# Modulation products turned round, the first joined to the loading stage, and input and context loaded in parts

**Profile.** The page is one execution under the profiler, slowest core; times in us unless marked ns, Lnnn a source line. Parts: engine busy times, 40 slices in busy tenths (PEclk is TensorE's granted clock), DMA queues, the critical chain, the costliest instruction groups (busy, mean ns, idle before and its releaser), DMA issues. The chain is left out here.

```text
span 4354.4 us, 84485 instructions
## 1 busy us (share of the span) xinstructions
PE 4080.7 (94%) x32618; PEld 1615.1 (37%) x32618; DVE 3222.0 (74%) x4710; ACT 3073.6 (71%) x5269; POOL 171.9 (4%) x230
## 2 busy tenths in 40 slices
PE   6899999999998999998899998979999997999989
PEld 3233336545563222224333334632222233333346
DVE  6899974431036999997699995169999976999960
ACT  2899991211114999996599995139999974999961
POOL 1000000000002000000200000020000002000000
PEclk9999998999998999999999999989999998999999
DMA  2000000010001000000100001010000000000000
GB/s 69 12 20 16 16 21 26 1 57 0 0 8 21 18 14 17 18 13 9 22 17 16 19 13 36 1 28 16 14 18 18 13 9 18 19 17 16 16 22 20
DMA packets 87677, 78.62 MB, mean 18 GB/s; under 512 B 42516, under 2 KB 75749, under 8 KB 87276
## 3 DMA queue, kind: packets, MB, share of 16 engines
q1 hardware_dynamic: 86316, 72.12, 7.1%
q10 hardware_dynamic: 960, 1.10, 0.2%
HBM read 27.30 MB, written 2.10 MB: 7 GB/s over the span
## 5 line engine op out<-in xcount | busy, mean ns | idle before, releaser
L728 ACT ACTIVATE L3sat_p<-L3sat_s,L3sat_alpha 128x512 f32<-128x512 f32 x1024 | 613.2, 691 | 21.2 <-PE L3sat_s L642 20.9
L728 ACT ACTIVATE L2sat_p<-L2sat_s,L2sat_alpha 128x512 f32<-128x512 f32 x1024 | 613.2, 691 | 20.9 <-PE L2sat_s L642 20.6
L830 DVE TENSOR_REDUCE L2sat_mx<-L2sat_ring 128x2 f32<-128x1024 f32 x512 | 592.0, 1217 | 39.1 <-PE L2sat_ring L622 34.6
L830 DVE TENSOR_REDUCE L3sat_mx<-L3sat_ring 128x2 f32<-128x1024 f32 x512 | 592.0, 1218 | 36.6 <-PE L3sat_ring L622 32.1
L728 ACT ACTIVATE L2cat_p<-L2cat_s,L2cat_alpha 128x512 f32<-128x512 f32 (+1 forms) x832 | 505.6, 690 | 17.5 <-PE L2cat_s L642 12.2
L728 ACT ACTIVATE L3cat_p<-L3cat_s,L3cat_alpha 128x512 f32<-128x512 f32 (+1 forms) x832 | 505.6, 690 | 16.6 <-PE L3cat_s L642 11.4
L728 ACT ACTIVATE L0at_p<-L0at_s,L0at_alpha 128x512 f32<-128x512 f32 (+1 forms) x832 | 505.5, 690 | 15.4 <-PE L0at_s L642 10.5
L830 DVE TENSOR_REDUCE L2cat_mx<-L2cat_ring 128x2 f32<-128x802 f32 x512 | 480.1, 987 | 42.8 <-PE L2cat_ring L622 29.9
L830 DVE TENSOR_REDUCE L3cat_mx<-L3cat_ring 128x2 f32<-128x802 f32 x512 | 479.7, 986 | 42.5 <-PE L3cat_ring L622 29.7
L830 DVE TENSOR_REDUCE L0at_mx<-L0at_ring 128x2 f32<-128x802 f32 x512 | 479.8, 987 | 40.6 <-PE L0at_ring L622 27.9
L653 PE MATMUL L3sat_acc<-L3sat_p,L3sat_v 128*32 128x256 f32 x4096 | 329.0, 393 | 2.0 <-ACT L3sat_p L728 1.8
(11 more groups left out here) (509 smaller groups left out, 4952.7 us busy)
## 6 DMA issues: line engine op xcount, KB each, us to landing
L2sat_k<-L2s_part SPq DMA_DIRECT2D x93, 64.0 KB, 2.3
L3sat_k<-L3s_part SPq DMA_DIRECT2D x93, 64.0 KB, 2.3
L0at_k<-L_part SPq DMA_DIRECT2D x93, 50.0 KB, 2.2
L2cat_k<-L2c_part SPq DMA_DIRECT2D x93, 50.0 KB, 2.2
L3cat_k<-L3c_part SPq DMA_DIRECT2D x93, 50.0 KB, 2.2
L_w<-in_L_xcond_e_w SPq DMA_DIRECT2D x3, 1536.0 KB, 11.3
L0at_q<-L_part SPq DMA_DIRECT2D x189, 16.0 KB, 1.8
L2sat_q<-L2s_part SPq DMA_DIRECT2D x189, 16.0 KB, 1.8
```

The source lines that it names most:

```text
L728: nc.scalar.activation(b.p[0:rows, tile_at % PB, u, :], b.s[0:rows, unit % 3, :], ACT.Exp, scale=b.alpha[0:rows, 2:3]).then_inc(s.probs, 1)
L830: nc.vector.tensor_reduce(b.mx[:, gr.job % 2, gr.at:gr.at + gr.count], b.ring[:, gr.bank:gr.bank + gr.count, 0:WIDE], AX.X, ALU.max).then_ ...
```

**Timings so far.**

| | before |
|---|---|
| median of 3 runs | 4354.61 us |
| the profiled execution's own time | 4356.16 us |
| its span | 4354.4 us |
| mean granted TensorE clock | 0.973 |
| PE busy | 4080.7 us (94%) |
| VectorE busy | 3222.0 us (74%) |
| ScalarE busy | 3073.6 us (71%) |
| first stage and m0 | 0 to about 34.2 us |
| stage m2 | about 668 to 684 us |
| stage m3 | 2818.7 to 2833.8 us |

**Reference program.**

```python
# block L0: two matrices 256 x 512
def _ada_ln(x, c, W_ss, b_ss):
    mu = jnp.mean(x, axis=-1, keepdims=True)
    var = jnp.mean((x - mu) ** 2, axis=-1, keepdims=True)
    h = (x - mu) / jnp.sqrt(var + EPS)
    ss = jax.nn.silu(c) @ W_ss + b_ss
    scale, bias = jnp.split(ss, 2, axis=-1)
    return (1.0 + scale)[:, None, :] * h + bias[:, None, :]
...
xq = _ada_ln(x_q, t_vec, Wss_q, bss_q)          # x_q: 2048 rows
xkv = _ada_ln(x_kv, t_vec, Wss_kv, bss_kv)      # x_kv: the context, 1601 rows
...
# blocks L2 and L3: one matrix 256 x 1536 each
c_proj = jax.nn.silu(c) @ W_mod + b_mod
shift_a, scale_a, gate_a, shift_m, scale_m, gate_m = jnp.split(c_proj, 6, axis=-1)
x_norm = modulate(_ln(x), shift_a, scale_a)     # t * (1 + scale) + shift
...
x = x + gate_a[:, None] * attn_out
```

**Modification.** The first stage and the first modulation become one stage: TensorE multiplies as soon as the first modulation's matrices have landed. x comes in two parts and the context in four; the first modulation's loads are issued right after x, the context after them, the mask loads last, and the mask's two operations on VectorE come after the context statistics. In all three modulations the condition (one column) is now the stationary operand and the matrix is streamed, 512 columns at a time, so that the result is a line on one partition; lines are copied from PSUM by VectorE and ScalarE in turns, and turned into columns with matmuls of one row by a constant 1. The gates are computed between the lines and the columns.

```diff
@@ -150,29 +150,90 @@
 
 
 
-def start(nc, g, a, also):
+MOD_SEMS = ["rows_ready", "rows_dve", "rows_act", "cols_ready", "gates_ready", "mod_done"]
+
+
+def mod_tiles(ncol, gates):
+
+    n = ncol * P // BANK
+    return ([("line", [P, BANK], F32)], [("rows", [P, BANK], F32), ("cols", [P, n, BANK], F32), ("gate", [P, max(1, gates), BANK], F32)])
+
+
+def mod_pe(nc, g, pe, s, b, w, ncol, gates=(), brow=None):
+
+    n, each = ncol * P // BANK, BANK // P
+    for k in range(KC):
+        for i in range(n):
+            mm = nc.tensor.matmul(b.rows[32 * i:32 * i + 1, :], g.silu[:, k:k + 1], w[:, k, i * BANK:(i + 1) * BANK], start=(k == 0), stop=(k == KC - 1))
+    mm.then_inc(s.rows_ready, 1)
+    for i, c in enumerate(gates):
+        for k in range(KC):
+            nc.tensor.matmul(b.gate[:, i, 0:D], g.silu_b[:, k, :], w[:, k, c * P:c * P + D], start=(k == 0), stop=False)
+        nc.tensor.matmul(b.gate[:, i, 0:D], g.ones[0:1, :], brow[0:1, i, :], start=False, stop=True).then_inc(s.gates_ready, 1)
+    for i in range(n):
+        if i % 2:
+            pe.wait_ge(s.rows_act, i // 2 + 1)
+        else:
+            pe.wait_ge(s.rows_dve, i // 2 + 1)
+        for c in range(each):
+            mm = nc.tensor.matmul(b.cols[:, i, c:c + 1], b.line[32 * i:32 * i + 1, c * P:(c + 1) * P], g.ones[32 * i:32 * i + 1, 0:1], start=True, stop=True)
+    mm.then_inc(s.cols_ready, 1)
+
+
+def mod_act(nc, act, s, b, ncol):
+
+    act.wait_ge(s.rows_ready, 1)
+    for i in range(1, ncol * P // BANK, 2):
+        nc.scalar.activation(b.line[32 * i:32 * i + 1, :], b.rows[32 * i:32 * i + 1, :], ACT.Copy).then_inc(s.rows_act, 1)
+
+
+def mod_dve(nc, g, dve, s, b, bcol, ncol, mod0, scales, gates=(), gate0=0):
+
+    n, each = ncol * P // BANK, BANK // P
+    dve.wait_ge(s.rows_ready, 1)
+    for i in range(0, n, 2):
+        nc.vector.tensor_copy(b.line[32 * i:32 * i + 1, :], b.rows[32 * i:32 * i + 1, :]).then_inc(s.rows_dve, 1)
+    if gates:
+        dve.wait_ge(s.gates_ready, len(gates))
+        nc.vector.tensor_copy(g.gate[:, gate0:gate0 + len(gates), :], b.gate[:, :, 0:D]).then_inc(s.mod_done, 1)
+    dve.wait_ge(s.cols_ready, 1)
+    done = 2 if gates else 1
+    nc.vector.tensor_tensor(g.mod[:, mod0:mod0 + ncol].rearrange("p (i c) -> p i c", c=each), b.cols[:, :, 0:each],
+                            bcol[:, :].rearrange("p (i c) -> p i c", c=each), ALU.add).then_inc(s.mod_done, 1)
+    dve.wait_ge(s.mod_done, done)
+    for c in scales:
+        v = g.mod[:, mod0 + c:mod0 + c + KC]
+        nc.vector.tensor_scalar(v, v, 1.0, None, ALU.add).then_inc(s.mod_done, 1)
+
+
+def start(nc, g, a, w, bcol, group):
 
     full = CTX // P
     rest = CTX - full * P
-    with stage(nc, "start", ["cond_in", "x_in", "ctx_in", "mask_set", "mask_in", "small_in", "const", "silu_done", "bcast",
-                             "done", "ctx_stats", "ctx_aggr", "mask_done", "mask_out"] + STAT_SEMS,
-               [("cst", [P, CT, 6], F32), ("mcol", [P, CT], mybir.dt.uint8), ("mrow", [1, CTX], mybir.dt.uint8), ("mrowh", [1, CTX], F16)]) as (s, b, block):
+    part = [(0, 4), (4, 8), (8, full)]
+    sb, ps = mod_tiles(8, 0)
+    with stage(nc, "start", ["cond_in", "x_in0", "x_in1", "ctx_in0", "ctx_in1", "ctx_in2", "ctx_in3", "mask_set", "mask_in", "small_in", "const", "silu_done", "bcast",
+                             "done", "ctx_stats", "ctx_aggr", "mask_done", "mask_out"] + STAT_SEMS + MOD_SEMS,
+               [("cst", [P, CT, 6], F32), ("mcol", [P, CT], mybir.dt.uint8), ("mrow", [1, CTX], mybir.dt.uint8), ("mrowh", [1, CTX], F16)] + sb, ps) as (s, b, block):
+        x_in, ctx_in = [s.x_in0, s.x_in1], [s.ctx_in0, s.ctx_in1, s.ctx_in2, s.ctx_in3]
+
         @block.sync
         def _(sp):
             with nc.allow_non_contiguous_dma("a condition vector, one word per partition"):
                 sp.dma_start(g.cond[:, :], a.cond_1024.rearrange("o (k p) -> p (o k)", p=P)).then_inc(s.cond_in, 16)
-            sp.dma_start(g.x[:, :, :], a.x[0].rearrange("(t p) d -> p t d", p=P)).then_inc(s.x_in, 16)
+            for i in range(2):
+                sp.dma_start(g.x[:, 8 * i:8 * (i + 1), :], a.x[0, 8 * i * P:8 * (i + 1) * P].rearrange("(t p) d -> p t d", p=P)).then_inc(x_in[i], 16)
+            start_loads(nc, sp, group)
+            for i, (t0, t1) in enumerate(part):
+                sp.dma_start(g.ctx[:, t0:t1, :], a.ctx_1024[0, t0 * P:t1 * P].rearrange("(t p) d -> p t d", p=P)).then_inc(ctx_in[i], 16)
+            sp.dma_start(g.ctx[0:rest, full, :], a.ctx_1024[0, full * P:CTX]).then_inc(ctx_in[3], 16)
+            sp.dma_start(b.mrow[:, :], a.mask_BxS2_bf0).then_inc(s.mask_in, 16)
             sp.wait_ge(s.mask_set, 1)
             with nc.allow_non_contiguous_dma("the mask, one byte per partition; norm vectors, one word"):
                 sp.dma_start(b.mcol[:, 0:full], a.mask_BxS2_bf0[0, 0:full * P].rearrange("(t p) -> p t", p=P)).then_inc(s.mask_in, 16)
                 sp.dma_start(b.mcol[0:rest, full:full + 1], a.mask_BxS2_bf0[0, full * P:CTX].rearrange("(p o) -> p o", o=1)).then_inc(s.mask_in, 16)
                 sp.dma_start(g.affine[:, 0], as_columns(a.L1_xcond_ln_gamma)).then_inc(s.small_in, 16)
                 sp.dma_start(g.affine[:, 1], as_columns(a.L1_xcond_ln_beta)).then_inc(s.small_in, 16)
-            sp.dma_start(b.mrow[:, :], a.mask_BxS2_bf0).then_inc(s.mask_in, 16)
-            for group in also:
-                start_loads(nc, sp, group)
-            sp.dma_start(g.ctx[:, 0:full, :], a.ctx_1024[0, 0:full * P].rearrange("(t p) d -> p t d", p=P)).then_inc(s.ctx_in, 16)
-            sp.dma_start(g.ctx[0:rest, full, :], a.ctx_1024[0, full * P:CTX]).then_inc(s.ctx_in, 16)
             sp.wait_ge(s.mask_done, 2)
             sp.dma_start(g.mask_row, b.mrowh[:, :]).then_inc(s.mask_out, 16)
 
@@ -189,10 +250,18 @@
             pool.wait_ge(s.const, 3)
             nc.gpsimd.tensor_copy(g.ident_h[:, :], g.ident[:, :]).then_inc(s.const, 1)
 
+        @block.tensor
+        def _(pe):
+            pe.wait_ge(s.silu_done, 1)
+            pe.wait_ge(s.const, 1)
+            loaded(pe, group)
+            mod_pe(nc, g, pe, s, b, w, 8)
+
         @block.scalar
         def _(act):
             act.wait_ge(s.cond_in, 16)
             nc.scalar.activation(g.silu[:, :], g.cond[:, :], ACT.Silu).then_inc(s.silu_done, 1)
+            mod_act(nc, act, s, b, 8)
             finish_statistics_act(nc, g, act, s)
 
         @block.vector
@@ -203,59 +272,51 @@
             dve.wait_ge(s.const, 1)
             for k in range(KC):
                 nc.vector.tensor_scalar(g.silu_b[:, k, :], g.ones[:, :], g.silu[:, k:k + 1], None, ALU.mult).then_inc(s.bcast, 1)
-            dve.wait_ge(s.x_in, 16)
             for t in range(TT):
+                if t % 8 == 0:
+                    dve.wait_ge(x_in[t // 8], 16)
                 nc.vector.bn_stats(g.st[:, t, :], g.x[:, t, :]).then_inc(s.stats, 1)
             for t in range(TT):
                 dve.wait_ge(s.stats, t + 1)
                 nc.vector.bn_aggr(g.mv[:, t, :], g.st[:, t, :]).then_inc(s.aggr, 1)
+            loaded(dve, group)
+            mod_dve(nc, g, dve, s, b, bcol, 8, 0, [0, 4])
             finish_statistics_dve(nc, g, dve, s, 1e-5)
 
-            dve.wait_ge(s.mask_in, 48)
-            nc.vector.tensor_scalar(g.keep[:, :], b.mcol[:, :], -1.0, 1.0, ALU.mult, ALU.add).then_inc(s.mask_done, 1)
-            nc.vector.tensor_scalar(b.mrowh[:, :], b.mrow[:, :], MASKED, None, ALU.mult).then_inc(s.mask_done, 1)
-            dve.wait_ge(s.ctx_in, 32)
             dve.wait_ge(s.mask_set, 2)
             rows = [r for _, r in cut(CTX, P)]
             for t, r in enumerate(rows):
+                for i, (t0, _) in enumerate(part):
+                    if t == t0:
+                        dve.wait_ge(ctx_in[i], 16)
+                if t == full:
+                    dve.wait_ge(ctx_in[3], 16)
                 nc.vector.bn_stats(b.cst[0:r, t, :], g.ctx[0:r, t, :]).then_inc(s.ctx_stats, 1)
             for t, r in enumerate(rows):
                 dve.wait_ge(s.ctx_stats, t + 1)
                 nc.vector.bn_aggr(g.mv_ctx[0:r, t, :], b.cst[0:r, t, :]).then_inc(s.ctx_aggr, 1)
-
-
-def modulation(nc, g, name, w, bcol, group, ncol, mod0, scales, gates=(), brow=None, gate0=0):
-
-
-    with stage(nc, name, ["cols_ready", "gates_ready", "dve_done"], [],
-               [("cols", [P, BANK], F32), ("gate", [P, max(1, len(gates)), BANK], F32)]) as (s, b, block):
+            dve.wait_ge(s.mask_in, 48)
+            nc.vector.tensor_scalar(g.keep[:, :], b.mcol[:, :], -1.0, 1.0, ALU.mult, ALU.add).then_inc(s.mask_done, 1)
+            nc.vector.tensor_scalar(b.mrowh[:, :], b.mrow[:, :], MASKED, None, ALU.mult).then_inc(s.mask_done, 1)
+
+
+def modulation(nc, g, name, w, bcol, group, ncol, mod0, scales, gates, brow, gate0):
+
+    sb, ps = mod_tiles(ncol, len(gates))
+    with stage(nc, name, MOD_SEMS, sb, ps) as (s, b, block):
         @block.tensor
         def _(pe):
             loaded(pe, group)
-
```

(30 more changed lines are left out.)

**Predicted.** TensorE sets the pace of the 4354 us, but the change acts only at three seams where it waits or does little: first stage 1, m2 1, m3 3, about 5 us, giving 4349.5 us, range 4342 to 4357.

**Outcome.** Change in run time: -0.59%.

The changed kernel takes 4331.95 us, the median of 5 runs (4326.94 to 4337.31), against 4354.61 us in 5 runs of the kernel before beside it: a ratio of 0.9941 with a 95% interval of 0.9927 to 0.9956, which is 19 to 32 us less; the medians differ by 22.7. The profiled execution has a span of 4330.2 us, 24.2 less than before.

What follows compares the result with a forecast made beforehand.

Steps and rivals of the forecast that it cites:

- The price of a streamed pass: In m2 and m3, 12 passes of 512 columns cost 5.1 us at full clock, 10.2 at half.
- m2 and m3: Modulation stages of 16 and 15 us: about 12 us at full clock, 22 at half; 1 and 3 us won.
- The turning: In m2 and m3, the 24 passes turning lines into columns take 2.6 to 4.9 us.
- The clock: m3 starts at full clock and its streamed columns should hold it there; m2 starts at half and recovers midway.
- The feared case: Half clock in all three modulations, streamed products cost double: m2 and m3 lose 6 us each, 4366 us; over 0.2% slower: 0.07.
- The first stage: Loading with m0 joined ends at 32 to 34 us against 34.2; gain about 1 us, 4 if matrices and products come early.
- The matrices: In the first stage, the first modulation's matrices are there at about 14 us.
- the products: In the first stage, the first modulation's first products take 5 to 7 us.
- The columns: In the first stage, after line copies and turning, the modulation's columns come at 22 to 24 us.
- The mask's store: At the end of the first stage, the store of the mask takes 2.3 us and now ends the stage.

Runs made afterwards that it cites:

- the two halves of the change measured by themselves: Each against the kernel before: only m2 and m3 in the changed form, 4334.16 us; only the loading stage with m0 joined changed, 4344.2 us.

**Why the prediction was wrong.**

The forecast was 4349.5 us, 5 us less, and the kernel takes 4331.95 us, 22.7 us less by the medians. Main cause of the gain: the modulations got short, because the streamed products write to different groups of 32 partitions and run side by side. With the whole change but all lines on partition 0, so that the same passes run one after the other, the kernel took 4342.95 us: half of the gain was gone, and 10.0 us of it at the three changed seams. With only m2 and m3 in the new form, and the first stage as before, it took 4334.16 us against 4354.09. What is left of the seams' gain with the passes in a row, 8.5 us, is 3.2 us of the first stage and 5.3 us of m2 and m3, there by the gates' products, which ran at a better clock (3.2 us in each instead of 6.4 and 6.3).

**The price of a streamed pass, the step that failed.** The forecast priced 12 passes of 512 columns at 5.1 us at full clock and 10.2 at half, from full-width products (58 passes of 256 columns in 12.00 us). That is right for passes in a row: on one partition they took 5.31 us at a granted clock of 1.00. But the kernel writes its lines to partitions 0, 32 and 64, and then the 12 passes took 1.89 us at a clock of 1.00 (in the kernel with only m2 and m3 turned), and 2.48 and 2.92 us in the changed kernel's m3 and m2. The page before had a row of such products, though not of one-column ones: the attention's products with 32 output partitions, here in the kernel before,

```profile
L653 PE MATMUL L2sat_acc<-L2sat_p,L2sat_v 128*32 128x256 f32 x4096 | 328.9, 393 | 2.0 <-ACT L2sat_p L728 1.8
```

which come to 328.9 / 4096 = 0.080 us a pass, where 256 columns take 0.21 us when the output has all 128 partitions. A duration alone does not show it: a full-width pass lasts 379 ns, nearly as long as the 393 ns here. The distance between passes does, 80 ns against 0.21 us for the same 256 columns. The Trainium skill, page "TensorE: Matmul & The Clock Gate", section "Part 3: Packing small matmuls — row/col tiling", says that matmuls on different tiles of the array run concurrently and gives 2.38 times for three column tiles; here the three gave 5.31 / 1.89 = 2.8 times.

**m2 and m3.** The forecast gave them 1 and 3 us. From the last product in front to the first operation behind, m2 went from 19.8 to 12.8 us and m3 from 17.6 to 12.3: 7.0 and 5.3 us. With the passes in a row it was 3.6 and 1.7, together 5.3 against the forecast's 4: most of the miss is the price of the passes. The old form paid 10.03 us (m2) and 7.89 us (m3) for 48 passes, each with a 128x128 weight load for one streamed column. The new one pays rows and turning, 2.92 + 2.74 and 2.48 + 2.31 us: 4.4 and 3.1 us less. The turning was put at 2.6 to 4.9 us for 24 passes, and came out at or just under the low end; it too profits from the spread, with 2.74 us against 4.10 on one partition at the same granted clock of 0.64. The copies of the lines (0.59 us on ScalarE, 1.40 on VectorE for two) lie beside the gates' products and cost nothing.

**The clock.** The forecast had m3 held at full clock by its streamed columns. It was not held there: the window of the stage shows 0.74 (0.59 before), and m2 0.71 (0.51 before). Yet the better clock was a part of the gain: the gates' products, whose code is the same, took 6.4 and 6.3 us at 0.50 before and 3.9 and 4.2 us at 0.83 and 0.74 in the changed kernel, 2.5 and 2.1 us less. Where m3 ran at 1.00 throughout, in the kernel with only m2 and m3 turned, its seam was 10.3 us instead of 12.3. The feared case, all at half clock and each stage 6 us longer, was far from happening, as it used the same wrong price.

**The first stage.** Forecast 32 to 34 us against 34.2, found 28.2. The matrices were put at 14 us, landed for the products at 13.47; the products at 5 to 7 us took 3.58, two side by side; on one partition they took 6.21, inside the forecast. The columns came at 19.46 us instead of 22 to 24. The mask's store, feared at 2.3 us, took 1.6 (26.53 to 28.12). So the chain of steps was right and again the price of the products was off. With joining alone, loads whole and in the old order, the next stage started at 32.99 us: the new loading, order and parts together, is worth 4.8 of the 6.2 us. In the changed kernel's profiled execution 2.1 us were given back directly behind, in the transposes of the next stage (17.4 us instead of 15.3), where the granted clock was 0.56 and 0.64:

```profile
28.00:35.00 7.00, 5.33 (x29) 5.33 (x30) 6.81 (x23) 2.08 (x4) 0.00 (x0) 0.56 0.40 113
35.00:44.00 9.00, 5.71 (x30) 5.50 (x29) 8.00 (x17) 2.81 (x4) 0.00 (x0) 0.64 0.00 0
```

This is not a cost of the change as far as the runs show. With a pause added some 650 us later, the kernel before took 17.4 us for the same stage and the changed one 15.3: at this place the clock differs from execution to execution in both forms. The eight kernels' means are 16.4 us with the old first stage (three kernels) and 16.6 with the joined one (five).

**What is left.** The changed seams are 18.5 us, and the profiled executions differ by 24.2. The other 5.7 us lie in stages with unchanged code. The expert block is one of them: in the kernel before its granted clock dips in it, in the changed one it does not. Windows of the kernel before and, below, of the changed one (which is 9.4 us ahead there) over this place, with length, busy time of PE, PEld, DVE, ACT and POOL, and the granted clock:

```profile
955.00:990.00 35.00, 32.43 (x123) 15.89 (x122) 18.25 (x56) 4.96 (x7) 0.00 (x0) 0.90 0.51 177
```

```profile
950.00:980.00 30.00, 29.07 (x122) 14.95 (x123) 19.22 (x58) 4.96 (x7) 0.00 (x0) 1.00 0.60 206
```

The block took 615.1 to 615.3 us in the four kernels where m2 was slow or had the pause behind the old form, and 608.5 to 614.2 us in the four with m2 turned and spread. The same 1968 matmuls kept TensorE busy for 589.8 us before, 586.7 in the changed kernel and 582.6 with only m2 and m3 turned, which covers the differences in length (3.0 and 6.6 us). That looks like a real part of the gain, of 1 to 7 us, but why the clock was better is open: a pause of about 2 us behind m2 did not shorten the block in the kernel before (615.2), and lengthened it in the changed one (from 612.1 to 614.2) while the whole took 4329.5 us. The other unchanged stages moved by 5 to 7 us from trace to trace in both directions, so for them one trace of each kernel decides nothing.

The single runs tell more, as each has its time and its mean granted clock. The 33 runs of the kernel before reach from 4343.41 us at 0.976 to 4360.11 at 0.972 and 4360.09 at 0.971; over all 83 runs of these kernels, each compared with the mean of its own kernel, the time falls by about 2.5 us for 0.001 of the clock (an estimate by a straight line). The kernel before has a mean of 0.9734, the changed one 0.9744: by this estimate 2 to 3 of its 22.7 us go with the clock, and the rest is near the 18.5 us of the seams. With only m2 and m3 turned the mean is 0.977, so 9 of the 20 us go with the clock, that of the two stages themselves included. This may be why the two halves of the change measured by themselves, 20 and 10 us, sum to more than the 22.7 of both; with intervals of 4 to 6 us each side, chance may do as much. The Trainium skill, page "TensorE: Matmul & The Clock Gate", section "Part 1: The HAM clock gate (the "warmup" mystery)", says that the monitor which sets the clock runs free of the kernel, so that the point of a change varies between runs. The traces agree in so far as the half-clock stretches in the expert block and in the transposes of block L0 fell at other places in different kernels with the same code there.

**What to carry to other kernels.**

Before pricing a narrow product, look at which partitions its outputs have: 12 passes whose outputs lie in three groups of 32 partitions ran 2.8 times as fast as the same passes on one partition (1.89 against 5.31 us). A row of the same profile shows it in advance: there a narrow pass comes every 80 ns, and a full-width one of the same 256 columns every 0.21 us. A product with one vector was cheaper with the vector as the stationary operand, even with the turning back to columns added, but only with the lines spread: 4.8 and 5.7 us against 7.9 and 10.0. With all lines on one partition it was 9.4 and 9.7 us. When a small stage is joined to a loading stage, how the loads are ordered and cut decides whether it fits in: here it was 4.8 of 6.2 us. And a difference of some microseconds in a stage whose code is the same is first compared between several executions: the same transposes took 2.93 or 5.57 us, in the kernel before and in the changed one alike.

**What the runs showed of the hardware.**

The granted clock of 1.00 that the windows print for the first modulation cannot be taken for TensorE's speed (26.4 to 33.6 us in the kernel before, 13.4 to 17.1 us in the changed one). In m0 the one-column passes had weight loads of 333 ns and the changed kernel's row passes durations of 1057 ns, as in the later modulations at half clock (up to 338 ns for the gates' loads, 1061 ns for row passes), against 186 and 589 ns at 1.00. The view of one line (weight loads first, then matmuls; shortest, median and longest duration in ns) shows it for the changed kernel:

```profile
L167 PE MATMUL m_rows<-m_w,g_silu x24: 589/754/1061, 664.9 to 2806.0; 128*1 128x512 f32 x24
...
L167 PE MATMUL start_rows<-m_w,g_silu x8: 1012/1057/1061, 13.5 to 16.0; 128*1 128x512 f32 x8
```

Loading one partition of 128 values took as long (181 to 187 ns) as loading 128 partitions (186 to 190 ns) at full clock, while one column of 128 took 79 to 83 ns. The Trainium skill, page "TensorE: Matmul & The Clock Gate", section "LDWEIGHTS (loading the stationary operand)", says that the number of columns counts and not the contraction dimension; these numbers agree.
